# Decay rows of a gated cross-attention kernel sent by GpSimd's software DMA queue in place of SyncE's hardware queue

**Profiler page.** One profiled execution on the slowest core, in us unless ns is written; L12 is line 12 of the kernel. 1 busy time (PEld: TensorE's weight loads), 2 busy tenths in 40 slices (PEclk: granted clock), 3 DMA queues, 4 the chain that ended last, 5 costly groups with the idle time before them and its releaser, 6 DMA issues.

```text
span 116.1 us, 2498 instructions; the slowest of 8 cores (114.0 to 116.1 us)
## 1 busy us (share of the span) xinstructions
PE 103.8 (89%) x825; PEld 95.5 (82%) x825; DVE 75.1 (65%) x288; ACT 58.4 (50%) x147; POOL 48.1 (41%) x87
## 2 busy tenths in 40 slices
PE   6859995199998999999999999999999999999850
PEld 6749594189596999799999969999899999999740
DVE  5655996014998697577368977368987657524562
ACT  4073347033353888854975623636644846636220
POOL 7538970008057305749401959500767802330000
PEclk9985599755599999999999999999999999999996
DMA  2999999940000000000000000000010000100011
GB/s 75 167 303 225 261 228 234 358 175 3 0 9 0 0 6 3 0 0 8 0 0 0 8 0 0 0 0 0 6 45 0 0 6 6 45 0 0 6 45 45
DMA packets 2887, 6.58 MB, mean 57 GB/s; under 512 B 432, under 2 KB 1710, under 8 KB 2618
## 3 DMA queue, kind: packets, MB, share of 16 engines
q1 hardware_dynamic: 2682, 5.77, 18.2%
q0 software_dynamic: 192, 0.65, 2.2%
HBM read 5.86 MB, written 0.52 MB: 55 GB/s over the span
## 4 chain that ended last, share of the span: by engine, by line
PE 65%; DVE 13%; DMA 9%; issue 4%; POOL 3%; ACT 1%; SPq 1%; DVEq 0%; POOLq 0%
PE pb L1330 23%; DMA er<-least 7%; PE pb L1320 7%; PE pb L1321 6%; PE pb L1322 6%; PE pa L1193 4%; PE pa L1235 2%; DMA xs<-in_x 2%; PE pa L1179 2%; POOL rstd L422 2%; PE pa L1167 2%; PE pa L1352 2%; PE pa L1300 2%; PE pb L1167 1%; PE pa L1350 1%
## 5 line engine op out<-in xcount | busy, mean ns | idle before, releaser
L635 ACT ACTIVATE hT<-pb,prm 128x256 f32<-128x256 f32 x64 | 26.8, 469 | 16.1 <-PE pb L1322 15.9
L1330 PE MATMUL pb<-w2s,hT 128*128 128x128 f32 x256 | 33.8, 275 | 0.0
L1330 PEld LDWEIGHTS pb<-w2s,hT 128*128 128x128 f32 x256 | 31.1, 192 | 0.2 <-ACT hT L635 0.2
L986 DVE SCALAR_TENSOR_TENSOR acc<-pb,wr,acc 128x128 f32<-128x128 f32 x56 | 17.2, 343 | 15.7 <-PE pb L1330 15.6
L1320 PE MATMUL pb<-xnh,w1l 128*128 128x256 f32 x64 | 20.7, 324 | 0.0
L1322 PE MATMUL pb<-xnh,w1h 128*128 128x256 f32 x64 | 18.1, 282 | 0.0
L1321 PE MATMUL pb<-xnl,w1h 128*128 128x256 f32 x64 | 18.0, 282 | 0.0
L1320 PEld LDWEIGHTS pb<-xnh,w1l 128*128 128x128 f32 x64 | 12.2, 190 | 1.1 <-issue 0.8
L1321 PEld LDWEIGHTS pb<-xnl,w1h 128*128 128x128 f32 x64 | 12.1, 190 | 0.0
L1322 PEld LDWEIGHTS pb<-xnh,w1h 128*128 128x128 f32 x64 | 12.1, 188 | 0.0
L477 POOL TENSOR_TENSOR w1l<-w1f,w1h 128x512 fp32r<-128x512 f32 x4 | 5.4, 1379 | 14.0 <-ACT w1h L595 14.0
(11 more groups left out here) (187 smaller groups left out, 211.0 us busy)
## 6 DMA issues: line engine op xcount, KB each, us to landing
w1f<-in_w SPq DMA_DIRECT2D x1, 1024.0 KB, 15.2
w2s<-in_w SPq DMA_DIRECT2D x1, 1024.0 KB, 11.2
vbd<-in_ctx_v SPq DMA_DIRECT2D x1, 792.0 KB, 9.2
out<-res SPq DMA_DIRECT2D x4, 128.0 KB, 1.8
er<-in_er_in POOLq DMA_DIRECT2D x1, 420.0 KB, 15.7
xs<-in_x SPq DMA_DIRECT2D x1, 384.0 KB, 5.0
gmat<-in_gens SPq DMA_DIRECT2D x1, 384.0 KB, 6.2
cT<-in_ctx_t SPq DMA_DIRECT2D x1, 384.0 KB, 7.3
```

What stands on the lines that cost most here:

```text
L635: a.activation(hT[:, e % 2, f, :], pb[:, f, 0:T], ACT.Gelu, bias=b1[:, HF * e + f:HF * e + f + 1]).then_inc(s_h, 1)
L986: ins = v.scalar_tensor_tensor(out=acc[:, par, c, :], in0=product, scalar=weight, in1=acc[:, par, c, :], op0=ALU.mult, op1=ALU.add)
L1330: ins = m.matmul(pb[:, 2 + e % 2, D * c:D * c + D], hT[:, e % 2, f, P * c:P * c + P], w2s[:, HF * e + f, :], start=(f == 0), stop=(f == HF ...
```

**Old kernel.**

| | us |
|---|---|
| time, median of 3 runs (lowest to highest) | 118.02 (117.92 to 118.3) |
| the profiled execution's own time | 118.0 |
| span of its slowest core (core 6), shown in the profile | 116.1 |
| spans of the eight cores | 114.0 to 116.1 |
| PE busy in the span | 103.8 (89%) |
| DVE busy | 75.1 (65%) |
| ACT busy | 58.4 (50%) |
| POOL busy | 48.1 (41%) |

**Computes.**

```python
log_fg = jax.nn.log_sigmoid(fg)
cums = cumulative sum of log_fg, with a zero in front
fg_mat = cums[..., :, None] - cums[..., None, :]
fg_mat = jnp.where(mask, fg_mat, -jnp.inf)[..., 1:, 1:]
log_D = fg_mat + ig[..., None, :]
max_log_D = jnp.max(log_D, axis=-1, keepdims=True)
D = jnp.exp(log_D - max_log_D)
C = qk * D
normalizer = jnp.maximum(jnp.abs(C.sum(-1, keepdims=True)), jnp.exp(-max_log_D))
h = jnp.einsum('bnst,bntd->bnsd', C / (normalizer + EPS_BACKEND), vh)
```

**Modification.** The three small transfers of each batch are issued by GpSimd, whose DMAs go by the software queue, and no longer by SyncE. In GpSimd's program those of batch 0 stand between the two starts of the series, those of batch 1 after the second of four parts of `w1l`. SyncE's other transfers keep their order and have no wait between them until the stores.

```diff
@@ block.sync
-            def decay_rows(i):
-
-                sp.wait_ge(s_fixed[i], 16 * 2)
-                sp.wait_ge(s_av, i + 1)
-                sp.dma_start(el[i][GATE_ROW:GATE_ROW + NH], av[i][:, :]).then_inc(s_rows[i], 16)
-                sp.wait_ge(s_least, i + 1)
-                for b in range(2):
-                    sp.dma_start(er[i][MAX_ROW + b:MAX_ROW + b + 1], least[i][:, S * b:S * b + S]
-                                 ).then_inc(s_rows[i], 16)
-
...
             sp.dma_start(prm[:, :], params).then_inc(s_params, 16)
-            decay_rows(0)
             load_tiles(vbd, ctx_v, 1, s_v)
             sp.dma_start(w2s[:, :, :], w2).then_inc(s_w2, 16)
-            decay_rows(1)
             for t in range(TILES):
                 store(t)
...
@@ block.gpsimd
+            def decay_rows(i):
+
+                pool.wait_ge(s_fixed[i], 16 * 2)
+                pool.wait_ge(s_av, i + 1)
+                g.dma_start(el[i][GATE_ROW:GATE_ROW + NH], av[i][:, :]).then_inc(s_rows[i], 16)
+                pool.wait_ge(s_least, i + 1)
+                for b in range(2):
+                    g.dma_start(er[i][MAX_ROW + b:MAX_ROW + b + 1], least[i][:, S * b:S * b + S]
+                                ).then_inc(s_rows[i], 16)
...
             query_rstd(1)
-            for i in (1, 0):
-                series_start(i)
+            series_start(1)
+            decay_rows(0)
+            series_start(0)
             g.memset(wT[:, :], 0.0)
             g.memset(b2r[:, :, :], 0.0).then_inc(s_empty_rows, 1)
             for i in range(W1_PARTS):
                 weights_low(i)
+                if i == 1:
+                    decay_rows(1)
             pool.wait_ge(s_params, 16)
             base_sum(0)
```

**After the run.**

| | before | after |
|---|---|---|
| time, median (lowest to highest), us | 118.16 (117.92 to 118.41) | 122.98 (122.69 to 123.11) |
| span of the slowest core, us | 116.1 (core 6) | 121.1 (core 4) |
| spans of the eight cores, us | 114.0 to 116.1 | 117.5 to 121.1 |

What follows compares the result with a forecast made beforehand. The prediction took the kernel to be bound by a small transfer, batch 0's last rows, that delays TensorE's exponents; landing them 0.5 us earlier, with the other terms nothing, gave 118.02 - 0.5 = 117.5 us, range 116.2 to 119.2.

Steps and rivals of the forecast that it cites:

- Batch 1's rows counted as nothing: Batch 1's rows, issued by GpSimd with DMA engines nearly idle; issues cost GpSimd and SyncE alike, so nothing was counted.
- Batch 0's rows forecast to land 0.5 us earlier: Batch 0's last rows, behind batch 1's fixed rows in the software queue: landed at 22.4 instead of 22.86, gaining 0.5 us.
- The prediction's rival: Small packets wait on late DMA engines, three transfers need 2 us after 21.9: 119.0 us; slower by over 0.3%: chance 0.32.
- GpSimd's second series start: On GpSimd, behind batch 0's three issues: this start moves by some 2.3 us, into idle time.
- SyncE's earlier issue of the values and second weights: On SyncE, once the rows leave it: adds nothing, as its queue is full until these loads come.

**Why the prediction was wrong.**

The prediction was 117.5 us, in a range of 116.2 to 119.2; the kernel took 122.98 us against 118.16, outside the range and on the other side.

The main cause is no late landing. GpSimd issues the small transfers of batch 1 just ahead of its last two `w1l` operations, and so moves these to the start of VectorE's residual sum of tile 0 (from 0.42 to 0.04 us ahead of it). With the issues directly ahead and that start together, the sum waits for two GpSimd operations in place of one: 2.76 us and not 1.38. TensorE, whose transposes of the norm follow from the sum, idles 1.7 us ahead of them in place of 0.6 (slowest cores), and its clock falls from 2.4 to 1.2 GHz when it is about to enter the expert stage. With only batch 1's rows moved the kernel took 122.29 us (3.45% over before), with only batch 0's 118.76 us (0.57%). With all rows moved, but the last parts of `w1l` held back until the sum was done, it took 118.29 us and the sum 0.42. With no row moved, but three issues of unused tiles in that place on GpSimd, it took 122.56 us.

Point by point:

- **Batch 1's rows counted as nothing: the step that failed.** The prediction said that these rows are issued with the DMA engines nearly idle and that an issue costs GpSimd and SyncE alike, and so put the term at nothing. It measured 3.45%, some 4.1 us. The rows did land in time (on the slowest core at 35.2 us, for exponents that start at 36.3). The prediction did not ask what GpSimd does right behind the issues, and who works beside that. The profile before held a warning that the later runs make readable: the residual sum took 1.38 us, and takes 0.42 with no `w1l` in front. The Trainium skill (SBUF — State Buffer, "Who interferes with whom") states that a VectorE instruction with two SBUF inputs contends with a GpSimd instruction that reads SBUF, calls their shared port pair an exclusive lock, and says that the order of issue decides who blocks. The traces of the kernel before and of those without issues directly ahead of `w1l` agree: the sum ends 0.3 us after the first `w1l` operation, or takes 0.42 us when it starts first. In the changed kernel the sum waited for two operations, though it was due 0.04 us after the first had begun; there the measurement decides.
- **The clock was left out.** The prediction had no term for TensorE's clock. The later sum put 1.2 us on the way from the exponents of tile 0 to the transposes of the norm, on the slowest core. From there to the first expert matmul it was 2.4 us more, and 0.9 us in the expert stage, with the granted clock at 0.50 from 40 to 46 us. With 12 more products of warm-up in the idle time the clock stayed at 1.00, the expert stage was back at 76.0 us, and the kernel took 120.42 us, with the sum as slow as ever. The Trainium skill (TensorE: Matmul & The Clock Gate, "Part 1: The HAM clock gate") describes two levels of the clock, set by how busy TensorE has been; the trace agrees, 1.00 or 0.50 on either side of each change. Not every core fell alike: of the eight, four ran the exponents of tiles 2 and 3 wholly at the lower level (3.62 us), one wholly at the upper one (1.89 us). That one had idled the longest ahead of the transposes, 2.13 us, against 1.60 to 1.90 on the four; so the length of this idle time alone does not tell which core falls, and what does is not shown.
- **Batch 0's rows forecast to land 0.5 us earlier: wrong in sign.** The forecast landing at 22.4 us was met (median over the cores 22.4), in part by luck: the fixed rows ahead of it landed at a median of 21.3 us and not 21.9, and the rows followed them by 0.6 to 1.8 us and not 0.5. And it was compared with 22.86 us, which is the latest core of the profile before; the median there was 21.9. With only batch 0's rows moved the kernel took 0.57% more, 0.6 to 0.7 us. The prediction's rival, that the small packets behind the fixed rows need some 2 us of their own, came near on the slowest core (1.8 us). In 19 to 22 us 107 packets of the software queue passed on one core, where before there were 8 on that core.
- **Right:** GpSimd's second series start fell into idle time, and SyncE's earlier issue of the values and second weights changed nothing to be seen: with batch 0 moved, everything from the exponents of tile 0 to the first expert matmul took 17.2 us, as before.

What stays open is why the sum misses its turn between two `w1l` operations when DMA issues lie directly ahead of them. Starting `w1l` 0.04 us ahead of the sum without an issue gave 1.51 us (118.31 us in all), and issues 3 us earlier with the same start gave 1.50 or 1.51. In both of these kernels GpSimd cleared an unused tile directly ahead of `w1l`; the same start with nothing directly ahead was not run, so that the issues do harm is not told apart from the clearing preventing it. Issues that touch `w1l` gave 2.72 to 2.79 us in every run and on every core. Whether touching issues would do the same with `w1l` 0.4 us ahead was not shown: in the kernel made for it, with two issues, a gap of 0.62 us was left (117.96 us, the sum 1.38).

**What to carry to other kernels.**

Before work is moved to an engine, look at what that engine does next and which operation of another engine runs beside it; three short issues on GpSimd, 1.7 us in all and put into idle time, cost 4 us here. The shift of what follows was not enough for the loss by itself. Where GpSimd and VectorE both read SBUF, let the operation on the critical path start first: one wait on GpSimd took a loss of 4.8 us away, and in the kernel before, delaying `w1l` until 0.17 us after the sum had started gave 0.6%. Read a landing on all cores, not on the slowest alone, and when TensorE's idle time grows, look at its clock in the windows behind it before you count only the idle time.

**What the hardware showed that was not expected.**

- A VectorE sum of two tiles (128x256) took 0.42 us when it started first, 1.38 to 1.51 us when it started 0.03 to 0.42 us behind two GpSimd operations (2.5 us together), and 2.72 to 2.79 us beside the same two when a DMA issue on GpSimd ended where they began.
- After VectorE's `av` of batch 1, SyncE began its issue 0.08 us later in the kernel before (31.13 to 31.21); GpSimd began 0.70 us later in the changed one (31.62 to 32.32). The issues themselves took 0.5 to 0.8 us each on GpSimd and 0.65 to 0.75 on SyncE, for the rows of `er`.
- The loss by the clock is uneven: with the same code and the same sum the eight cores needed 18.5 to 21.0 us from the exponents of tile 0 to the first expert matmul, where before all needed 17.2.
